# All eight experts' second product in native fp32

**Trace summary.** The page is one execution under the profiler, slowest core; times in us unless marked ns, Lnnn a source line. Parts: engine busy times, 40 slices in busy tenths (PEclk is TensorE's granted clock), DMA queues, the critical chain, the costliest instruction groups (busy, mean ns, idle before and its releaser), DMA issues.

```text
span 160.6 us, 2047 instructions
## 1 busy us (share of the span) xinstructions
PE 125.8 (78%) x642; PEld 86.7 (54%) x642; DVE 122.9 (77%) x346; ACT 86.1 (54%) x152; POOL 37.2 (23%) x59
## 2 busy tenths in 40 slices
PE   6999879798898688898999956899999930008892
PEld 4677555373365456656666534778675820006650
DVE  4986897134169999999866765788838899999893
ACT  3335474325529458867778055416345499491480
POOL 1003202020503050849500039742201000000000
PEclk9999996899999999999999999999999998555999
DMA  4991000000074123031200000000000000000003
GB/s 144 349 414 45 2 0 0 0 0 0 8 230 168 52 81 119 11 131 42 89 4 0 0 0 0 2 0 4 2 0 0 0 0 2 0 0 4 0 0 131
DMA packets 3101, 8.17 MB, mean 51 GB/s; under 512 B 265, under 2 KB 1289, under 8 KB 2834
## 3 DMA queue, kind: packets, MB, share of 16 engines
q1 hardware_dynamic: 3088, 8.03, 14.3%
q10 hardware_dynamic: 2, 0.00, 0.0%
HBM read 7.48 MB, written 0.56 MB: 50 GB/s over the span
## 4 chain that ended last, share of the span: by engine, by line
PE 38%; DVE 28%; issue 15%; ACT 10%; DMA 3%; POOL 2%; POOLq 1%; DVEq 0%; ACTq 0%; SPq 0%
PE bank L1145 6%; PE bank L1141 5%; PE bank L1142 4%; PE bank L1118 4%; DVE hidden L834 3%; DVE low_parts L841 3%; PE bank L1257 3%; PE bank L1125 2%; DVE amax_u L995 2%; DMA q_exp<-gates 2%; PE bank L1269 2%; DVE amax_g L995 2%; DVE hidden L1029 2%; DVE amax_p L1000 2%; ACT wexp L601 2%
## 5 line engine op out<-in xcount | busy, mean ns | idle before, releaser
L1118 PE MATMUL bank<-zero 128*128 128x256 f16 x168 | 25.3, 301 | 16.8 <-ACT ng L597 15.1
L1118 PEld LDWEIGHTS bank<-zero 128*128 128x128 f16 x168 | 17.4, 108 | 21.3 <-ACT ng L597 15.5
L495 ACT ACTIVATE hidden<-bank 128x512 f32<-128x512 f32 x32 | 18.9, 593 | 7.7 <-PE bank L1145 7.3
L366 POOL TENSOR_TENSOR we_lo<-wexp,we_hi 128x512 fp32r<-128x512 f32 (+1 forms) x8 | 12.8, 1607 | 37.7 <-ACT we_hi L453 30.4
L841 DVE TENSOR_TENSOR low_parts<-hidden,high_parts 128x512 fp32r<-128x512 f32 x20 | 15.3, 765 | 2.3 <-ACT high_parts L501 2.2
L501 ACT ACTIVATE high_parts<-hidden 128x512 fp32r<-128x512 f32 x20 | 12.6, 632 | 8.3 <-DVE hidden L834 8.0
L1141 PE MATMUL bank<-xhi,we_hi 128*128 128x512 f32 x32 | 15.1, 472 | 1.2 <-ACT xhi L437 1.2
L834 DVE TENSOR_TENSOR hidden<-hidden,q_soft 128x512 f32<-128x512 f32 x16 | 12.4, 785 | 4.7 <-ACT q_soft L513 3.5
L1145 PE MATMUL bank<-xlo,we_hi 128*128 128x512 f32 x32 | 12.9, 402 | 1.0 <-DVE xlo L726 1.0
L353 POOL TENSOR_TENSOR rstd<-var,neg_half 128x4 f32<-128x4 f32 x6 | 6.1, 1018 | 29.1 <-DVE var L637 29.1
L1142 PE MATMUL bank<-xhi,we_lo 128*128 128x512 f32 x32 | 12.6, 394 | 0.0
(11 more groups left out here) (242 smaller groups left out, 291.6 us busy)
## 6 DMA issues: line engine op xcount, KB each, us to landing
wexp<-in_experts SPq DMA_DIRECT2D x2, 1024.0 KB, 8.1
q_exp<-gates SPq DMA_DIRECT2D x3, 512.0 KB, 3.5
q_soft<-gates SPq DMA_DIRECT2D x3, 512.0 KB, 3.6
wq<-in_lpbq SPq DMA_DIRECT2D x1, 576.0 KB, 10.0
stream<-in_x SPq DMA_DIRECT2D x2, 256.0 KB, 3.4
xn<-gates SPq DMA_DIRECT2D x1, 512.0 KB, 5.7
out<-hidden SPq DMA_DIRECT2D x2, 256.0 KB, 2.0
pa<-in_packa SPq DMA_DIRECT2D x1, 325.0 KB, 3.5
```

Source lines behind the costliest of these rows:

```text
L366: pool.tensor_tensor(w_lo[e][:, cols], raw(e)[:, cols], w_hi[e][:, cols].bitcast(f32), ALU.subtract)\
L495: act.activation(ge[u % NB][:, :], bank[4 + u % NB][:, :], ACT.Gelu).then_inc(gelu_done, 1)
L1118: mm(bank[b][:, 0:256], zero16[:, 0:128], zero16[:, 0:256], start=True, stop=True)
```

**Starting point.**

| | before |
|---|---|
| median of three runs (lowest to highest) | 167.25 us (161.99 to 167.89) |
| profiled execution: its time, its span | 162.34 us, 160.6 us |
| mean granted TensorE clock of it | 0.947 |
| TensorE busy (matmuls) | 125.8 us, 78% |
| VectorE busy | 122.9 us, 77% |
| ScalarE busy | 86.1 us, 54% |
| GpSimd busy | 37.2 us, 23% |
| L841, low parts, VectorE | 20 x 765 ns |
| L501, high parts, ScalarE | 20 x 632 ns |

**Task.**

```python
logits = tokens @ router_w.T                      # 1024 x 8
topv, topi = jax.lax.top_k(logits, 2)
w = softmax(topv)
gate = zeros((T, 8)).at[arange(T)[:, None], topi].add(w)
out = zeros_like(tokens)
for e in range(8):
    h = gelu(tokens @ w1[e].T, approximate=False)  # 1024 x 256
    y = h @ w2[e].T                                # 1024 x 128
    out = out + gate[:, e:e + 1] * y
```

**Modification.**

`NATIVE` lists the experts whose second product is native. It held 0, 1 and 7, and now holds all eight.

```diff
-        NATIVE = (0, 1, EXPERTS - 1)
+        NATIVE = tuple(range(EXPERTS))
```

**After the run.** Change in run time: -2.8%.

| | before | after |
|---|---|---|
| median, all executions (lowest to highest) | 164.73 us (161.99 to 167.89) | 158.01 us (157.49 to 160.60) |
| profiled execution, its span | 162.34 us, 160.6 us | 157.82 us, 156.1 us |
| VectorE busy | 122.9 us | 108.6 us |
| ScalarE busy | 86.1 us | 74.5 us |
| GpSimd busy | 37.2 us | 28.3 us |

The ratio is 0.972, with a 95% interval of 0.967 to 0.978: faster by 2.8%, about 4.5 us. It leaves out disturbed executions (over 1.5% above the fastest of the same kernel), so it is not the ratio of these medians.

What follows compares the result with a forecast made beforehand. Bound: TensorE's expert stream, held up by VectorE's low parts. Going gapless saves at most 4.7 us, 3 us of dearer passes included; less 0.5 us for waits, 4.2 us: 162.3 to 158.1 us, range 156.8 to 163.4 us.

Steps and rivals of the forecast that it cites:

- VectorE's low parts cause the waits: Experts 1 to 7, about 44 to 90 us: VectorE spends 15.3 us on twenty low parts; their matmul waited 4.1 us.
- A native unit costs 0.85 us, 0.15 us more than a split one: Second product on TensorE: native unit 0.85 us, split unit 0.70 us; twenty native units add 3 us.
- TensorE streams without a gap, up to 0.5 us of waits: TensorE from 44.80 us: 40.1 us of passes, ending at 84.9 us instead of 89.56 us; 0.5 us allowed for waits.
- VectorE falls behind nowhere once it only gates: VectorE in the expert stream: 0.7 us of gating per 1.55 us of TensorE, with four units of buffering.
- The rest is one serial chain and shifts whole: Everything behind the expert stream: moves earlier by the full 4.2 us, from 162.3 to 158.1 us.
- The opposite case, that gate rows or weight-block operations on VectorE cause the gaps, for 165.4 us: Expert stream: gaps stay, from gate rows' transfers or VectorE's weight-block operations, plus 3 us of extra passes: 165.4 us.

**Why the prediction was right.**

The main cause: in the kernel before, the stage between the first native second product and the last sum of the experts took 46.45 us, 7.8 us more than its passes on TensorE need without a gap. Most of that was lost where a split product's third pass needed a low part (the gated value less its high part) that VectorE delivered too late. This happened at six of the twenty split units, which cost 6.3 us by the distance between the starts around them, and 6.4 us go when the low parts alone are left out. What is left then, 1.4 us, is mostly first passes that wait for ScalarE's high part.

Gapless, 20 split units at 0.70 us, 8 native ones at 0.86, 24 first products at 0.70 and 0.99 us of weight transposes make 38.7 us. The kernel after spends 28 x 0.86 + 24 x 0.70 + 0.99 = 41.9 us on the passes and took 42.02 us. So 7.8 us of gaps were traded for 3.2 us of extra passes and 0.15 us of rest, a gain of 4.4 us in the stage; the profiled execution went from 162.34 to 157.82 us.

- *VectorE's low parts cause the waits.* Right. The prediction read this from 4.1 us of waits for low parts. With the low parts left out and everything else of the kernel before kept, the stage fell by 6.4 us to 40.04 us.
- *A native unit costs 0.85 us, 0.15 us more than a split one.* Right: the stream after runs at 1.553 us for a native and a first-product unit over 17 units. A native product costs 3.7 times the 0.233 us of one split pass on the same 512 columns. The Trainium skill, "FP8 and Floating Point Precision", section TensorE Precision Notes, says that true fp32 takes four passes through the array; the trace, with 3.7, nearly agrees with it.
- *TensorE streams without a gap, up to 0.5 us of waits.* Right: the matmul of the second product waited 0.0 us. The stage was to end at 84.9 us plus 0.5 us of waits, and TensorE ended at 81.91 + 3.45 = 85.36 us. The 0.5 us was luck: those waits did not come, but the stage began 0.23 us later, and 27 native products at 0.86 us instead of the 0.85 us of the sum add about 0.27 us.
- *VectorE falls behind nowhere once it only gates.* Right: its gating waited 18 us between 41.5 and 90 us, 13.3 us of it for a GELU, which waits for TensorE.
- *The rest is one serial chain and shifts whole.* Right within 0.3 us: 71.0 us of span behind the stage before, 70.7 us after. That the forecast of 158.1 us meets the median of 158.01 us to 0.1 us is luck too, since the executions after reach from 157.49 to 160.60 us.
- *The opposite case, that gate rows or weight-block operations on VectorE cause the gaps, for 165.4 us* (162.3 + 3 is 165.3). Wrong as a cause: these are untouched in the kernel after, and the gaps are gone. The weight operations did matter as the last straw: the two longest waits before (1.36 and 1.51 us) came shortly behind them, while VectorE, with its low parts, had no idle time between 55 and 75 us.
- *What the prediction left out.* First, GpSimd: operations of VectorE with two inputs ran up to 1.76 us instead of 0.69 us while GpSimd split weights. Halving GpSimd's split alone, in the kernel before, shortened the stage by 1.93 us. Restoring the full split in the kernel after cost nothing (42.04 against 42.02 us). So this gain cannot be added to the 6.4 us of the low parts: both are largely the same waits. Second, the reason why it is enough: VectorE need not become idle. With both parts still computed and read by nobody, and both weight splits halved, the stage took 42.78 us, 3.67 of the 4.43 us gained.

The runs also divide the gain, in one order of steps. Halving GpSimd's split brings 1.93 us (46.45 to 44.52). Native products in place of split ones, with ScalarE's split halved too and the parts still made, bring 1.74 us (to 42.78). Leaving out the parts brings the last 0.76 us (to 42.02). VectorE's own pace with its low parts, 1.60 us a unit after the first step and 1.59 us after the second, did not change in the second. TensorE's gapless pace slowed from 1.40 to 1.55 us, and what the stage took over its gapless passes fell from 5.8 to 0.9 us. Another order divides the gain otherwise: leaving out the low parts first brings 6.4 us, and the native products then cost 2.0 us.

What stays open is why the second step works: because TensorE's own pace now nearly meets VectorE's, or because it no longer waits for a product at the end of the chain gate, high part, low part. No run separates the two.

**What to carry to other kernels.**

A split product looks cheaper on TensorE (0.70 against 0.86 us a unit here), but its parts must be made elsewhere in time; compare the pace of the engine that makes them, with everything else it does in that stage, to TensorE's pace. When the makers are slower and the gaps they cause exceed the extra passes (here 7.8 against 3.2 us), the dearer product without makers wins. Its price is known beforehand where the same trace has an unbroken stretch of it, from the distance between starts. Price the stage as passes at stream pace, subtract that from the stage's length, and the difference is the most that any change to the feeding engines can give.

**What the runs showed of the hardware.**

GpSimd's split of 256 columns took 0.74 us in one place and 5.63 us in another of the same kernel (before, with GpSimd's split halved). The GpSimd timeline of that kernel, then VectorE's from 67 to 76 us:

```profile
50.40 0.74 POOL L366 TENSOR_TENSOR we_lo<-wexp,we_hi 128x256 fp32r<-128x256 f32 x1 [7.95 <-ACT we_hi L453]
...
64.10 3.95 POOL L366 TENSOR_TENSOR we_lo<-wexp,we_hi 128x256 fp32r<-128x256 f32 x1 [5.10 <-ACT we_hi L453]
70.23 5.63 POOL L366 TENSOR_TENSOR we_lo<-wexp,we_hi 128x256 fp32r<-128x256 f32 x1 [2.19 <-ACT we_hi L453]
```

```profile
67.36 0.67 DVE L847 TENSOR_TENSOR y<-bank,xn 128x512 f32<-128x512 f32 x1
...
69.77 0.67 DVE L834 TENSOR_TENSOR hidden<-hidden,q_soft 128x512 f32<-128x512 f32 x1
70.37 0.67 DVE L841 TENSOR_TENSOR low_parts<-hidden,high_parts 128x512 fp32r<-128x512 f32 x1
...
74.58 0.67 DVE L834 TENSOR_TENSOR hidden<-hidden,q_exp 128x512 f32<-128x512 f32 x1
76.87 0.69 DVE L841 TENSOR_TENSOR low_parts<-hidden,high_parts 128x512 fp32r<-128x512 f32 x1 [1.61 <-ACT high_parts L501]
```

From 69.77 us VectorE started an operation with two inputs in SBUF every 0.60 us, undelayed, and GpSimd's operation did not finish; it ended at 75.86 us, 0.61 us after VectorE's row of them did (75.25 us). The split of 3.95 us ended at 68.05 us, and VectorE's L847 at 68.03 us: this operation reads just one input from SBUF, the other from a bank in PSUM. In the kernel after with high and low parts still computed, for nobody, the same two endings show, at 74.79 us (VectorE idle from 74.20 us) and at 66.97 us (L847 until 66.98 us). In the kernel before the delay also fell on VectorE (1.76 us at 58.56 us). The Trainium skill, "SBUF — State Buffer", section Who interferes with whom, says that a VectorE instruction with two SBUF inputs contends with a GpSimd instruction that reads SBUF, and that issue order decides who blocks. Both directions are seen here, and in these rows GpSimd lost to eight operations in a row.

TensorE's clock behind the stage differed between executions that did the same work at the same times. Windows of the kernel after, then of the kernel after with high and low parts still computed, for nobody; the third figure from the end is the granted clock:

```profile
88.00:93.00 5.00, 3.16 (x24) 2.07 (x20) 3.23 (x17) 2.14 (x5) 2.40 (x4) 1.00 0.00 0
93.00:98.00 5.00, 3.09 (x22) 2.47 (x23) 3.39 (x7) 2.77 (x6) 4.82 (x11) 1.00 0.01 2
```

```profile
88.00:93.00 5.00, 3.25 (x22) 2.42 (x20) 3.27 (x16) 2.14 (x5) 2.49 (x4) 0.91 0.00 0
93.00:98.00 5.00, 4.02 (x18) 3.30 (x18) 2.32 (x5) 1.99 (x4) 4.74 (x10) 0.50 0.00 2
98.00:103.00 5.00, 4.86 (x28) 3.64 (x28) 3.57 (x10) 1.82 (x3) 1.50 (x4) 0.91 0.00 0
```

In both, TensorE was on and off between 89 and 93 us, waiting for normalised tokens. In the second the clock then stood at 0.50, its lower level of 1.2 GHz, and a run of eight matmul records took 2.08 us instead of 1.16 us (first after, then with the parts):

```profile
95.21 1.16 PE L1354 MATMUL bank<-pb,xT 128*128 128x128 f32 x8 [0.69 <-ACT xT L437]
```

```profile
95.49 2.08 PE L1349 MATMUL bank<-pb,xT 128*128 128x128 f32 x8 [0.69 <-ACT xT L437]
```

The second kernel was 0.08 us ahead at 93.69 us and 1.62 us behind at 99.20 us, which is the 1.7 us by which its span behind the stage is longer (72.4 against 70.7 us). The kernel before with the low parts left out has such a stretch too (0.66 from 88 to 93 us). A difference of one or two microseconds between these kernels' times can be the clock's alone, so stages read from the trace separate what the times do not.
